# Opening of the expert rounds: first tiles' layer norms and folded-bias products inside the last recurrent block, first transposes ahead of the fold

**Trace summary.** One profiled execution on the slowest core, in us unless ns is written; L12 is line 12 of the kernel. 1 busy time (PEld: TensorE's weight loads), 2 busy tenths in 40 slices (PEclk: granted clock), 3 DMA queues, 4 the chain that ended last, 5 costly groups with the idle time before them and its releaser, 6 DMA issues.

```text
span 2020.9 us, 31810 instructions
## 1 busy us (share of the span) xinstructions
PE 1766.8 (87%) x11154; PEld 1560.5 (77%) x11154; DVE 1408.0 (70%) x2519; ACT 1031.1 (51%) x2084; POOL 820.8 (41%) x868
## 2 busy tenths in 40 slices
PE   5899999999988899999959899999389983999990
PEld 4788888888877778888858788888267682899990
DVE  4665556556432888777757987776699787788886
ACT  4344334434422344555546345554597462888882
POOL 2132232223211114777721157777222040788840
PEclk8899999999998899999979999999699985899995
DMA  4100000000014130666653326665700013678857
GB/s 156 63 1 11 10 10 0 10 10 0 10 44 138 63 121 16 198 199 195 197 174 125 102 77 198 205 188 149 248 32 1 1 63 121 228 273 273 265 176 260
DMA packets 147081, 233.01 MB, mean 115 GB/s; under 512 B 28178, under 2 KB 103188, under 8 KB 141972
## 3 DMA queue, kind: packets, MB, share of 16 engines
q1 hardware_dynamic: 123348, 167.04, 25.1%
q0 software_dynamic: 23616, 64.52, 10.5%
HBM read 175.65 MB, written 55.33 MB: 114 GB/s over the span
## 4 chain that ended last, share of the span: by engine, by line
PE 44%; DVE 10%; ACT 3%; DMA 1%; issue 1%; POOL 1%; SPq 0%; POOLq 0%; DVEq 0%; ACTq 0%
PE bank L170 34%; PE bank L2045 3%; PE bank L1217 2%; PE bank L2460 1%; PE bank L1226 1%; DVE d_back L2610 1%; PE bank L2270 1%; DVE d_back L2612 0%; DVE x L2615 0%; DVE close_back L1453 0%; DVE d_hot_in L2336 0%; PE bank L2101 0%; DVE x L1954 0%; PE bank L2260 0%; DVE c_l L1980 0%
## 5 line engine op out<-in xcount | busy, mean ns | idle before, releaser
L181 POOL TENSOR_TENSOR spare_g<-neg_half 128x1 f32<-128x1 f32 x80 | 20.5, 257 | 609.4 <-ACT a_sg L541 142.3
L170 PE MATMUL bank<-gT_hi,w_hi 128*128 128x512 f32 x592 | 246.1, 416 | 2.4 <-DVE gT_lo L1544 2.4
L170 PE MATMUL bank<-gT_hi,w_lo 128*128 128x512 f32 x592 | 237.7, 401 | 0.0
L170 PE MATMUL bank<-gT_lo,w_hi 128*128 128x512 f32 x592 | 236.2, 399 | 0.0
L1748 POOL DMA_INDIRECT got<-b_rows,b_gather_i x168 | 170.6, 1016 | 65.8 <-issue 50.6
L1544 DVE TENSOR_TENSOR gT_lo<-bank,gT_hi 128x512 fp32r<-128x512 f32 x148 | 97.2, 690 | 134.7 <-ACT gT_hi L1350 102.6
L170 PE MATMUL bank<-w_hi,m_hi 128*128 128x256 f32 x464 | 131.8, 284 | 5.2 <-DVE sent L1573 5.2
L1380 ACT ACTIVATE m_hi<-gs 128x512 fp32r<-128x512 f32 x116 | 72.9, 633 | 124.2 <-DVE gs L1551 67.5
L170 PEld LDWEIGHTS bank<-gT_hi,w_lo 128*128 128x128 f32 x592 | 113.2, 191 | 27.4
L170 PEld LDWEIGHTS bank<-gT_hi,w_hi 128*128 128x128 f32 x592 | 114.0, 193 | 23.0 <-DVE gT_lo L1544 2.5
L170 PE MATMUL bank<-w_lo,m_hi 128*128 128x256 f32 x464 | 131.6, 284 | 0.0
(11 more groups left out here) (455 smaller groups left out, 5747.0 us busy)
## 6 DMA issues: line engine op xcount, KB each, us to landing
v_raw<-in_units SPq DMA_DIRECT2D x39, 1024.0 KB, 4.9
w_raw<-in_units SPq DMA_DIRECT2D x56, 256.0 KB, 4.3
shared<-in_units SPq DMA_DIRECT2D x40, 256.0 KB, 3.4
b_rows<-x SPq DMA_DIRECT2D x16, 512.0 KB, 2.9
got<-b_rows SPq DMA_DIRECT2D x16, 512.0 KB, 3.9
close_back<-b_kept SPq DMA_DIRECT2D x16, 512.0 KB, 5.2
d_back<-d_kept SPq DMA_DIRECT2D x16, 512.0 KB, 8.7
w_raw<-b_folded SPq DMA_DIRECT2D x26, 256.0 KB, 4.3
```

The costliest lines, as they stand in the source:

```text
L170: ins = pe.matmul(out, a, b, start=first and n == 0, stop=last and n == of - 1)
```

**Old kernel.**

- time, three runs: 2022.87, 2024.94, 2024.82 us; median 2024.82
- span of the profiled execution, first to last instruction: 2020.9 us
- median of the runs less that span: 3.9 us
- PE busy: 1766.8 us, 87% of the span
- DVE busy: 1408.0 us, 70%
- ACT busy: 1031.1 us, 51%
- POOL busy: 820.8 us, 41%

**Computes.**

```python
x = x + ga * _L0_attn_ref(h, ...)                 # recurrence, Wo, and its MLP (w_gate, w_up, w_down)
h = _layernorm(x, axis=-1) * (1 + cb) + sb        # "layer norms" of the change
x = x + gb * _L0_ffn_ref(h, ...)                  # two rounds, 6 experts and 2 shared units each:
    gate = (xf @ router_W[j] + router_b[j]) / TEMP            # logits, then the two best of 6 experts
    h = jnp.einsum('nh,ehi->eni', xf, exp_Wup) + exp_bup[:, None, :]
    h = jax.nn.silu(jnp.einsum('eni,eij->enj', h, exp_Wg) + exp_bg[:, None, :]) * h
    eo = jnp.einsum('eni,eih->enh', h, exp_Wdown) + exp_bdown[:, None, :]
```

**Change tried.**

- The 32 one-column products leave the end of the fold and stand in four pieces (`BIAS_UNITS`: 2, 3, 1 and 2 units) in the last block: before the `Wo` products, behind them, behind `turned_hidden`, and before the first `down` of tile 7. Their signal is `bias_ps`, their matrix `gate_raw` is loaded in one transfer behind `tT` of the last block (`fold_gate_sync`) instead of behind `wo_ps`, to another place in SBUF.
- The norms of tile 0 and tile 1 and the statistics of tile 2 move from the opening of the round into the last block and its tail on DVE and GpSimd (`prep_*`).
- `turn(0)` stands ahead of the fold, and the fold uses three banks (0, 1, 5) and not six. ACT takes the turned tile 0 between unit 1 and unit 2 of the fold, and rounds the first weights between unit 4 and unit 5.
- The eight tables go from the seam to the end of step 1 (`tables_vector`), the five loads behind them from behind tile 7's store to the last block, the load of `junk` behind the first weights.
- PE waits for the last unit's eviction only before `turn(1)`.

```diff
+FOLD_BANKS, FOLD_BIAS_BANK = (0, 1, 5), 2
+BIAS_UNITS = ((0, 1), (2, 3, 4), (5,), (6, 7))
...
+        else:
+            pe.wait_ge(r.fold_gate.sem, r.fold_gate.at(0))
+            fold_bias_tensor(pe, b, r, 0)
...
+        else:
+            fold_bias_tensor(pe, b, r, 1)
         turned_hidden(t)
...
+        else:
+            fold_bias_tensor(pe, b, r, 2)
...
+            if (l, second) == DOWN_AT[0]:
+                fold_bias_tensor(pe, b, r, 3)
             between(NB - 1, l, second)
...
+        if not more:
+            prep_stats_vector(v, b, r, 0)
         v.wait_ge(s.h1_kept.sem, s.h1_kept.at(t))
...
+        else:
+            prep_centre_vector(v, b, r, 0)
         v.wait_ge(s.rs3.sem, s.rs3.at(t))
...
+        else:
+            prep_modulate_vector(v, b, r, 0)
...
+        else:
+            prep_stats_vector(v, b, r, 1)
+            prep_centre_vector(v, b, r, 1)
...
     low(NB - 1, 3)
+    prep_modulate_vector(v, b, r, 1)
     for i in range(2):
         residual(NB - 1, i)
...
+    prep_stats_vector(v, b, r, 2)
...
+def fold_gate_sync(sp, b, s, r, d):
+    sp.wait_ge(s.tT.sem, s.tT.at(NB - 1))
+    sp.dma_start(b.gate_raw[:, :, :], d["gate0"].rearrange("e p n -> p e n")).then_inc(r.fold_gate.sem, 16)
...
+    if rnd == 0:
+        turn(Round(rnd).at(0))
+        pe.wait_ge(s.y.sem, s.y.at(NB - 1))
+        fold_tensor(pe, b, r)
+        pe.wait_ge(s.load_b.sem, s.load_b.at(0))
+        logits(Round(rnd).at(0))
+        pe.wait_ge(r.bias_folded.sem, r.bias_folded.at(0))
...
+        if now is None and rnd == 0:
+            pe.wait_ge(r.folded.sem, r.folded.at(U0 - 1))
...
+        if now is None and rnd == 0:
+            fold_scalar(act, b, r, 0, 2)
+            act.wait_ge(s.x_done.sem, s.x_done.at(NB - 1))
+            taken(after)
+            fold_scalar(act, b, r, 2, 5)
+            gate_weights(after)
+            up_weights(after)
+            fold_scalar(act, b, r, 5, U0)
...
-    if rnd == 0:
-        far(0)
-        nearer(0)
-        near(0)
-        far(1)
-        nearer(1)
-        near(1)
-        far(2)
...
+        if now is None and rnd == 0:
+            fold_vector(v, b, r)
+            taken(after)
+            gate_weights(after)
+            up_weights(after)
+            logits(after)
...
+        if rnd == 0 and j == 1:
+            tables_vector(v, b, s, link)
```

More of the change, by code:

```diff
@@ L1089, in b_sync @@
     if rnd == 0:
+        sp.wait_ge(s.zeroed.sem, s.zeroed.at(0))
+        for row in range(2):
+            sp.dma_start(b.junk[row:row + 1, 0, :], d["b_share"]).then_inc(s.load_share.sem, 16)
         sp.wait_ge(r.folded.sem, r.folded.at(U0 - 1))
@@ L1147, in fetch_sync, with fold_gate_of, fold_bias_tensor @@
         sp.dma_start(b.back[t % BACKS][:, i, :, :], kept[i * N + t * TB:i * N + (t + 1) * TB, :].rearrange("(c p) n -> p c n", p=P)).then_inc(r.fetched[t % BACKS].sem, 16)
+def fold_gate_sync(sp, b, s, r, d):
+    sp.wait_ge(s.tT.sem, s.tT.at(NB - 1))
+    sp.dma_start(b.gate_raw[:, :, :], d["gate0"].rearrange("e p n -> p e n")).then_inc(r.fold_gate.sem, 16)
 def fold_sync(sp, b, s, r, d):
     sp.wait_ge(s.wo_ps.sem, s.wo_ps.at(NB - 1))
[L1152 to L1155, removed]
+    for i, units in enumerate((slice(0, NS), slice(NS, U0))):
+        sp.dma_start(b.up_turned[:, units, :], d["up_turned0"][units].rearrange("e p n -> p e n")).then_inc(r.fold_in[i].sem, 16)
+def fold_gate_of(b, u):
+    return b.gate_raw[:, max(u - NS + 1, 0), :]
+def fold_bias_tensor(pe, b, r, piece):
+    for u in BIAS_UNITS[piece]:
+        for o in range(KD):
+            for k in range(KD):
+                col = COL["bup"] + u * KD + k
+                ins = pe.matmul(b.bank[FOLD_BIAS_BANK][:, u * KD + o:u * KD + o + 1], fold_gate_of(b, u)[:, k * D + o * P:k * D + (o + 1) * P], b.cols[:, col:col + 1], start=k == 0, stop=k == KD - 1)
+    ins.then_inc(r.bias_ps.sem, 1)
 def fold_tensor(pe, b, r):
     B = b.bank
-    gate = lambda u: b.gate_raw[:, max(u - NS + 1, 0), :]
     for u in range(U0):
@@ L1169, in fold_tensor, with fold_scalar @@
                 ins = pe.matmul(B[FOLD_BANKS[u % len(FOLD_BANKS)]][:, o * D:(o + 1) * D], b.up_turned[:, u, k * D + o * P:k * D + (o + 1) * P],
-                                gate(u)[:, k * D:(k + 1) * D], start=k == 0, stop=k == KD - 1)
+                                fold_gate_of(b, u)[:, k * D:(k + 1) * D], start=k == 0, stop=k == KD - 1)
         ins.then_inc(r.fold_ps.sem, 1)
[L1172 to L1184, removed]
+def fold_scalar(act, b, r, first, last):
+    for u in range(first, last):
         act.wait_ge(r.fold_ps.sem, r.fold_ps.at(u))
@@ L1293, in b_tensor @@
                     step(*(turning(turn_of.at(first + u + ahead), q) for ahead in range(3)))
-        if now is None:
+        if now is None and rnd == 1:
             turn(after)
@@ L1638, in b_vector, with tables_vector @@
             index_vector(v, b, link, r)
+def tables_vector(v, b, s, link):
+    v.wait_ge(s.load_b.sem, s.load_b.at(0))
+    v.wait_ge(s.load_share.sem, s.load_share.at(0))
+    v.tensor_copy(b.ones_r[:, :], b.ones[:, :]).then_inc(link.sem, 1)
+    v.wait_ge(link.sem, link.next())
+    v.tensor_copy(b.before, b.disp[:, DISP["before"]]).then_inc(link.sem, 1)
+    v.wait_ge(link.sem, link.next())
+    v.tensor_copy(b.every, b.ones[:, :]).then_inc(link.sem, 1)
+    v.wait_ge(link.sem, link.next())
+    v.tensor_scalar(b.junk[:, 0, :], b.junk[:, 0, :], float(NS), None, ALU.mult).then_inc(link.sem, 1)
+    v.wait_ge(link.sem, link.next())
+    bias_table_vector(v, b, link, b.junk[:, 0, :], b.junk[:, 1, :], b.bias_all)
 def picked_vector(v, b, link, r, rnd):
@@ L2741, in program @@
             b.gs = sb(sc, "gs", [P, KD, BS])
+            with ExitStack() as fold:
+                b.fold_gap = sb(fold, "fold_gap", [P, FOLD_GAP])
+                b.gate_raw = sb(fold, "gate_raw", [P, U0 - NS + 1, WM])
             b.up_turned = b.got.rearrange("p a c n -> p (a c n)").rearrange("p (e n) -> p e n", e=U0)
             dispatch_buffers(sc, "b", E0, NBB, BS)
[L2744 to L2745 removed]
             b.m_hi, b.m_lo = ([sb(sc, f"{n}{i}", [P, KD, BS], F32R) for i in range(2)] for n in ("m_hi", "m_lo"))
@@ L2870, in scalar_b @@
         def scalar_b(act):
-            fold_scalar(act, bB, rb)
-            act.wait_ge(s.x_done.sem, s.x_done.at(last))
             for rnd in range(R0):
@@ L2892, in tensor_b @@
         def tensor_b(pe):
-            fold_tensor(pe, bB, rb)
-            pe.wait_ge(s.x_done.sem, s.x_done.at(last))
             for rnd in range(R0):
```

127 lines of the change are left out of this document (58 added, 69 removed).

**Effect.** Change in run time: -1.2%.

The changed kernel runs in 1998.13 us (median of 4 runs, 1993.57 to 2002.09); beside them the kernel before took 2023.84. The ratio is 0.9876, 95% interval 0.9862 to 0.9890. It was run once more among the experiments: 1995.77 against 2022.39, ratio 0.9863 (0.9848 to 0.9878). The forecast was 2000.4, in a range of 1995.5 to 2007. (Time less span is 1.8 here. The forecast of 24.4 off does not depend on it.)

The account below looks back on a forecast made before the run. PE, busy 87% of the span, was taken as the bound, with idle and half-clock time behind tile 7's MLP. 22.9 + 1.9 - 0.4 = 24.4 us off the median of 2024.8 gives 2000.4, range 1995.5 to 2007.

Parts of the forecast that it names:

- The block, 0.2: Last block: the work put into PE's and DVE's gaps makes it end 0.2 us later, bounds 0 and 1.5.
- 1.2 until the fold starts: Seam: 1.2 us from the last `down` product to the fold, for tile 0's transposes and the residual's last addition.
- Fold 13.8 without a stall, logits 1.7: Seam on PE: the fold takes 13.8 us without stalling on three banks, the logits behind it 1.7 at full clock.
- gate(0) 22.9 earlier: Behind the fold: the first gate product starts at 646.3 where it was 669.23, 22.9 us earlier.
- The clock, 1.9: First step: at full clock `gate(0)` to `gate(1)` takes 8.25 us and not 10.15, 1.9 more gained.
- Tables, 0.4: End of step 1: DVE's eight table instructions make the next `gT_lo` 2.6 late, charged 0.4 us, bounds 0 and 2.6.
- The half microsecond of idle that I named as a sign in step 2: Step 2 in the changed profile: PE should be idle by about half a microsecond.
- more than 2 us of growth from gate(1) to the end: Sign of being wrong: the distance from `gate(1)` to the end grows by more than 2 us.
- more comes back: Rival, last block: filled gaps keep the clock for `Wo`, transposes and first gate products; some 4 us, 1996.4; chance 0.09.
- Less comes back: Rival, tables and block: tables cost PE the whole 2.6, the block loses 1.5 instead of 0.2; 2003.9; chance 0.11.
- The fold stalls: Rival, fold on three banks: `x_done` over 2.8 us late stalls PE; 5 us late costs 2.2, 2002.6; chance 0.05.
- The slower rival: Narrow pieces keep the clock at 0.50 from the `Wo` products to the first gate products; 2033.6; chance 0.02.

**Why the prediction was right.**

- *The block, 0.2.* Less the profile's shift of 0.56, the first `down` product comes 0.47 later (624.57 - 623.54 - 0.56); by the second profile 0.06 (30.18 - 30.12). Between them, this term isn't settled closer. The load landed 9.3 us after its issue at 579.76, at 589.1, inside the 586 to 593 of the prediction.
- *1.2 until the fold starts.* Measured 0.94: the fold stands 6.77 behind the first `down` product, before 5.83 (629.37 - 623.54). The cause was that of the prediction, the wait for the residual: with the transposes behind the fold it starts no earlier (6.79).
- *Fold 13.8 without a stall, logits 1.7.* 645.26 - 631.34 = 13.92, and 646.96 - 645.26 = 1.70. Three banks suffice.
- *gate(0) 22.9 earlier.* 669.23 - 646.96 = 22.27, with the shift 22.83.
- *The clock, 1.9.* 10.15 - 8.25 = 1.90. The stance behind it, that the row of narrow products takes the clock down however busy PE is, was argued from one stretch; the pair of runs with one and 128 columns bears it out.
- *Tables, 0.4.* Measured 0.10. What was off is the margin that DVE has before PE wants the next `gT_lo`: I took some 2 us, and 2.5 us of tables moved PE by 0.10, which puts it at about 2.4 (an estimate). By my own numbers, 2.6 late and 2 of margin, the charge would have been 0.6. The half microsecond of idle that I named as a sign in step 2 isn't there; the step is 0.07 longer.
- *The sum, 24.4.* 22.83 + 1.90 - 0.10 = 24.6, less the 0.56 that the profile was late from the start 24.1, and DVE's instructions are that far apart at 730 to 748 us of before. The spans differ by 25.0. The 0.9 between lies in later parts, where the distance between the two profiles wavers (24.6 at 1060 us of before, 23.0 at 1090, 22.5 at 1300 to 1550, 24.6 at 1829), which no run here explains. I had named more than 2 us of growth from gate(1) to the end as a sign of being wrong: the first profile has 1340.7 for 1341.5, the second 1345.7, some 4 more, though its seam is the same and nothing was edited there. So the terms up to gate(1) were right for the reasons given; that the medians come within a few microseconds (25.7 off, and 26.6 the second time) is partly luck, for the runs of the changed kernel alone span 8.5.

Of the rivals, *more comes back* had about the right price (its two terms, half of 6.4 and 1.4, add up to 4.6, where I wrote some 4) and the wrong condition: it said that filled gaps would keep the clock. With narrow products they don't (0.56), with wide ones they do, for 2.6 to 4.5. *Less comes back* charged up to 2.6 for the tables and 1.5 for the block; they took 0.10 and at most 0.47. *The fold stalls* didn't come (13.92). The slower rival failed as argued: the MLP's wide products brought the clock back to 1.00 by 614.

What the prediction didn't say is which part brings the gain. Put on one after the other, and read at gate(1): the bias products' move, with the three banks, ACT's order, the loads' new places and DVE's `fold_vector` behind the norms, brings 10.4 (55.84 - 45.40), then the tables 10.2 (45.40 - 35.19), the norms 0, the transposes 4.5 (35.20 - 30.66). With all else done and the bias products left behind the fold, 11.9 of it is missing. The parts are worth what stands behind them in the queue at the time, and in another order they would share the gain otherwise. The prediction booked the tables' move as a cost alone, 0.4; it is one of 0.1 where they are put, but with the norms in the opening it is also what frees 10.2. What the tables in their old place would cost with the norms in the block, no run tried.

**What to carry to other kernels.**

When work is moved out of a seam, look at each instruction that stays: an in-order engine with a late load at its head (here 2.5 us of tables behind a DMA) can keep much of the gain back, 10.2 of some 25 us here. Fill PE's gaps with wide products rather than narrow ones: at full clock, with a weight load for each, a record took 0.10 to 0.11 us at either width, and the clock stayed at 1.00 for what followed in both profiles with four wide pieces. And don't take a filler out of a gap without looking at the clock behind it.

**What the runs showed of the hardware.**

- Rows of one-column products lose the granted clock while PE is busy all the time: 1.00 to 0.50 after 3 us of them before, after 5 us in the run with them behind the fold. A row of 128 columns with the same 64 records kept 1.00. A record at full clock takes 0.10 to 0.11 us at either width (20 in 2.00 us; 64 in 7.14 for the wide row).
- The granted clock in the block falls at different moments in profiles of the same code: the stretch from 594 to 598 had 0.85 and 0.50 in the changed kernel's second profile and 1.00 in the version with the tables under the fold, with the same instructions up to there. The block's length falls in two groups, 30.1 to 30.6 and 28.7 to 29.2, with narrow pieces and with none alike: the two versions with the bias products behind the fold, whose blocks are the same, have 30.26 and 28.88. In 596 to 598 the clock is 0.61 or less in all of the first group and 1.00 in all of the second. A single profile doesn't settle terms under 1.5 us there.
- GpSimd's chain for `a_rs` beside DVE's centring of tile 0 was held up by 0.15: `a_v` comes 3.45 behind the last `a_xa` (603.44 - 599.99), before 3.30 (602.86 - 599.56), and 3.29 in the two versions with the norms in the opening; the prediction allowed 0.1.
